# Attention of two layers as one unrolled row of steps, with one masked reading a head

## What was changed

The loop is unrolled to 128 steps and a tail. Scores of a head lie in one tensor of three adjoining banks, and DVE reads all 1444 columns in one instruction; the queries are negated, so that the reading takes a minimum, which is the exponential's bias as it is. In a step PE takes the three transpose jobs of the head two before, then the three score matmuls, then projections, then weighted values. Jobs go to DVE and ACT alternately. The bias is made on POOL instead of DVE, and a batch's output is finished inside the next batch's steps.

```diff
+LAG, TAIL = 2, 7
...
+    NS = B * H
+    widths, at = [512, 512, S2 - 1024], [0, 512, 1024]
+    U, NR, NP = 3, 4, 3
...
+    def shares(s):
+        return "vav" if s % 2 == 0 else "ava"
...
+    extras = {s: [] for s in range(NS + TAIL)}
+    for n in range(B):
+        if n < B - 1:
+            for k, h in enumerate((1, 3, 4)):
+                extras[n * H + h].append((f"K{k}", n + 1))
+            for k, h in enumerate((7, 8, 9)):
+                extras[n * H + h].append((f"V{k}", n + 1))
+            if kind == 1:
+                for k, h in enumerate((10, 11, 12)):
+                    extras[n * H + h].append((f"G{k}", n + 1))
+        extras[(n + 1) * H + 2].append(("R", n))
+        extras[(n + 1) * H + 5].append(("O", n))
...
+    for s in range(NS + TAIL):
+        if 0 <= s - LAG < NS:
+            jobs += [((s - LAG, k), e) for k, e in enumerate(shares(s - LAG))]
+        jobs += [(x, OF[x[0][0]]) for x in extras[s]]
+    ring = Ring(jobs, banks=NR)
...
+        s_ps = s_.ctx.enter_context(nc.psum_tensor(f"attn{kind}_score", [P, 3 * BANK], F32))
...
+                def take(name):
+                    m = ring.index[name]
+                    if m >= NR:
+                        prev, e = ring.jobs[m - NR]
+                        pe.wait_ge(out_of[e], ring.emptied(0, prev, e))
+                    return bank(name)
+
+                def scores(s):
+                    n, h = divmod(s, H)
+                    if s:
+                        pe.wait_ge(max_ready, s)
...
+                    for u in range(U):
+                        i_ = nc.tensor.matmul(s_ps[0:T, at[u]:at[u] + widths[u]], Qs[n % 2][:, h, :],
+                                              stack[h // 4][:, h % 4, at[u]:at[u] + widths[u]], start=True, stop=True)
                     i_.then_inc(score_full, 1)
...
+                for s in range(NS + TAIL):
+                    if 0 <= s - LAG < NS:
+                        for k in range(3):
+                            turn(s - LAG, k)
+                    if s < NS:
+                        scores(s)
+                    for name in extras[s]:
+                        extra(name)
+                    n, j = divmod(s - 6, H)
+                    if s >= 6 and j % 4 == 0 and n < B:
+                        values(n, j // 4)
...
+                for s in range(NS + TAIL):
+                    if 0 <= s - LAG < NS:
+                        turned(s - LAG)
+                    if s < NS:
+                        expo(s)
+                    for name in extras[s]:
+                        extra(name)
...
+                def masked(s):
+                    n, h = divmod(s, H)
+                    if h == 0:
+                        dve.wait_ge(bias_ready, n + 1)
+                    if s >= NP:
+                        dve.wait_ge(ring_full, ring.full(0, (s - NP, 2)))
+                    dve.wait_ge(score_full, s + 1)
+                    v.tensor_tensor_reduce(prob[:, s % NP, :], s_ps[0:T, 0:S2], bias[n % 2][:], 1.0, FLT_MAX,
+                                           ALU.add, ALU.min, nmax[:, n % 2, h:h + 1]).then_inc(max_ready, 1)
...
+                for s in range(NS + TAIL):
+                    n, h = divmod(s, H)
+                    if s < NS:
+                        masked(s)
+                    if 0 <= s - LAG < NS:
+                        turned(s - LAG)
```

More of the change, by code:

```diff
@@ L371, in before @@
         return step * (len(self.jobs) if engine == "full" else self.total[engine]) + self.start[engine]
-LAGS = (3, 2, 3, 1)
+LAG, TAIL = 2, 7
 def attention(nc, K, kind, W, ins, ctxT_dram):
[L386 to L397, removed]
+    H, G, GW = NH, 4, 4
+    NS = B * H
+    widths, at = [512, 512, S2 - 1024], [0, 512, 1024]
+    SPLITS = [(0, 482), (482, 964), (964, S2)]
+    U, NR, NP = 3, 4, 3
@@ L414, in attention @@
[L414 to L460, removed]
@@ L461, in attention, with weighted_after @@
-    first = Ring(part_a + part_b, banks=NR)
-    ring = Ring(body, first.after(), banks=NR)
+    def shares(s):
+        return "vav" if s % 2 == 0 else "ava"
+    def weighted_after(s):
+        return sum(shares(x % H).count("a") for x in range(s + 1))
+    extras = {s: [] for s in range(NS + TAIL)}
[10 more added lines that the diff above has]
+        extras[(n + 1) * H + 5].append(("O", n))
@@ L464, in attention @@
+    OF = {"K": "a", "V": "v", "G": "a", "R": "a", "O": "v"}
+    first = [(f"K{k}", 0) for k in range(3)] + [(f"V{k}", 0) for k in range(3)]
+    if kind == 1:
+        first += [(f"G{k}", 0) for k in range(3)]
+    jobs = [(x, OF[x[0][0]]) for x in first]
+    for s in range(NS + TAIL):
[3 more added lines that the diff above has]
+    ring = Ring(jobs, banks=NR)
     with Scope(nc, f"attn{kind}") as s_:
@@ L476, in attention @@
[L476 to L505, removed]
@@ L526, in attention @@
[L526 to L548, removed]
+        kT = sb("k", [P, S2])
@@ new lines, in attention @@
+        kp = sb("kparts", [P, 3, S2], BF16)
+        stack = [sb(f"stack{i}", [ROWS, 4, S2], BF16) for i in range(4)]
+        Qs = [sb(f"Q{i}", [ROWS, H, T], BF16) for i in range(2)]
+        V = [sb(f"V{i}", [KC, NC_CTX, D]) for i in range(2)]
+        bias = [sb(f"bias{i}", [T, S2]) for i in range(2)]
+        prob = sb("prob", [T, NP, S2])
+        pT = sb("pT", [KC, 2, NC_CTX, GW, T])
+        nmax, den = sb("nmax", [T, 2, H]), sb("den", [T, 2, H])
+        rden = sb("rden", [T, H * 32])
+        R, Y = sb("R", [P, GW * T]), sb("Y", [P, GW * T])
@@ new lines, in attention @@
+        upd = sb("upd", [T, D])
+        ctxT = sb("ctxT", [P, S2])
+        if kind == 1:
+            mask, Gp = sb("mask", [T, S2], I32), sb("group", [T, S2])
+            GT = [sb(f"GT{i}", [KC, NC_CTX, T]) for i in range(2)]
+        else:
+            pad, attn = sb("pad", [T, S2], U8), sb("attn", [T, S2])
+        s_ps = s_.ctx.enter_context(nc.psum_tensor(f"attn{kind}_score", [P, 3 * BANK], F32))
+        r_ps, o_ps = s_.banks("ring", NR), s_.banks("av", 1)[0]
+        ready, cleared = sem("ready"), sem("cleared")
@@ new lines, in attention, with bank, split_op @@
+        av_full, y_ready, x_done = sem("av_full"), sem("y_ready"), sem("x_done")
+        k_split, kp_stored, q_loaded = sem("k_split"), sem("kparts_stored"), sem("q_loaded")
+        weighted, pad_scaled = sem("weighted"), sem("pad_scaled")
+        stack_loaded = [sem(f"stack{i}_loaded") for i in range(4)]
+        out_of = {"a": act_out, "v": dve_out}
+        def bank(name):
+            return r_ps[ring.bank(name)]
+        def split_op(eng, g, n, done):
+            u, op = divmod(done, 4)
+            lo, hi = SPLITS[u]
+            if done == 0 and n:
+                eng.wait_ge(kp_stored, 16 * n)
+            if op == 0:
+                eng.wait_ge(act_out, ring.emptied(0, (f"K{u}", n), "a"))
+            if n * NSPLIT + done:
+                eng.wait_ge(k_split, n * NSPLIT + done)
+            x, parts = kT[:, lo:hi], [kp[:, m, lo:hi] for m in range(3)]
+            if op % 2 == 0:
+                i_ = g.tensor_copy(parts[op // 2], x)
+            else:
+                i_ = g.tensor_tensor(x if op == 1 else parts[2], x, parts[op // 2], ALU.subtract)
+            i_.then_inc(k_split, 1)
@@ L640, in _ @@
[L640 to L648 removed]
+                load_q(0)
+                load_mask(0)
+                store_parts(0)
@@ new lines, in _ @@
+                for j in range(4):
+                    load_group(0, j)
+                for n in range(B):
+                    if n + 1 < B:
+                        sp.wait_ge(ring_full, ring.full(0, ("V2", n)))
+                        if kind == 1:
+                            sp.wait_ge(ring_full, ring.full(0, ("G2", n)))
+                        load_ctx(n + 1)
+                        sp.wait_ge(bias_ready, n + 1)
+                        load_mask(n + 1)
+                        sp.wait_ge(score_full, n * H + 1)
+                        load_q(n + 1)
+                        store_parts(n + 1)
+                        for j in range(4):
+                            load_group(n + 1, j)
@@ L666, in weight @@
-                def weight(step, par, h):
-                    for name, e in t_jobs(h):
-                        if e == "a":
-                            pool.wait_ge(act_out, ring.emptied(step, name, "a"))
-                            ch = job_chunks[name[1]]
-                            x = pT[:, (h // 4) % 2, ch[0]:ch[0] + len(ch), h % 4, :]
-                            nc.gpsimd.tensor_tensor(x, x, GT[par][:, ch[0]:ch[0] + len(ch), :], ALU.mult).then_inc(weighted, 1)
-                pool.wait_ge(ready, 1)
@@ L676, in _, with weight @@
-                if not SPLIT:
-                    side(0, 0, 0)
-                with pool.Fori(0, B // 2) as i:
-                    for par in range(2):
-                        n = i * 2 + par
-                        if SPLIT:
-                            for s in steps:
-                                if kind == 1:
```

(237 more changed lines are left out.)

512 lines of the change are left out of this document (88 added, 424 removed).

## What the kernel has to compute

```python
# second layer, for each batch (third: no group_prob, another bias)
q, k, v = heads(norm(x) @ wq + bq), heads(ctx @ wk + bk), heads(ctx @ wv + bv)
logits = einsum('bhqd,bhkd->bhqk', q, k) * dh ** -0.5 + neg[:, None]   # 100 x 1444 a head
attn = softmax(logits) * group_prob[:, None]
out = merge(einsum('bhqk,bhkd->bhqd', attn, v)) @ wo + bo
x = x + tanh(g) * out
```

## The kernel as it stood

| what | us |
|---|---|
| median of 3 runs | 2644.81 (2635.74 to 2652.96) |
| profiled execution, its time / its span | 2648.1 / 2646.4 |
| second layer's attention, 992 to 1512 us | 520: PE busy 459.61, DVE 400.97, ACT 298.97, POOL 248.93 |
| third layer's attention, 1786 to 2231 us | 445: PE busy 404.50, DVE 362.72, ACT 325.99, POOL 88.57 |
| granted clock of TensorE in the two | 0.84 and 0.94 |
| masked readings in both (L960) | 783, mean 0.653 |
| exponentials in both (L888) | 261, mean 1.502 |

### Its profile

The page is one execution under the profiler, slowest core; times in us unless marked ns, Lnnn a source line. Parts: engine busy times, 40 slices in busy tenths (PEclk is TensorE's granted clock), DMA queues, the critical chain, the costliest instruction groups (busy, mean ns, idle before and its releaser), DMA issues. The chain is left out here.

```text
span 2646.4 us, 49095 instructions
## 1 busy us (share of the span) xinstructions
PE 2021.2 (76%) x15800; PEld 1472.3 (56%) x15800; DVE 1746.5 (66%) x4431; ACT 1218.4 (46%) x2101; POOL 839.7 (32%) x844
## 2 busy tenths in 40 slices
PE   3799999999998528988889813129898988695758
PEld 2455655565565317877777602117787777352536
DVE  3687777877774327778778676437787878553344
ACT  0465655665563105556555500007776767221312
POOL 0366566666665004445444400001221111000000
PEclk6899999999998757889898855558999999896979
DMA  1100000000000064435353400264344333003510
GB/s 51 46 23 12 12 23 12 14 21 20 4 1 0 17 100 123 103 92 125 91 129 98 104 1 0 59 96 107 95 121 106 102 87 82 0 0 92 139 34 7
DMA packets 85684, 155.41 MB, mean 59 GB/s; under 512 B 25788, under 2 KB 63964, under 8 KB 80288
## 3 DMA queue, kind: packets, MB, share of 16 engines
q1 hardware_dynamic: 85456, 152.43, 23.9%
HBM read 122.43 MB, written 29.97 MB: 58 GB/s over the span
## 5 line engine op out<-in xcount | busy, mean ns | idle before, releaser
L960 DVE CUSTOM_DVE_ANT_0 attn_prob<-attn_score,attn_bias 100x482 f32<-100x482 f32 (+1 forms) x783 | 500.7, 653 | 130.6 <-PE attn_score L720 102.0
L731 PEld LDWEIGHTS attn_ring<-k_ident,attn_prob 100*121 100x121 f32 (+1 forms) x3072 | 467.2, 199 | 80.2 <-issue 31.5
L731 PE MATMUL attn_ring<-k_ident,attn_prob 100*121 100x100 f32 (+1 forms) x3072 | 477.5, 281 | 13.8 <-ACT attn_prob L888 8.2
L888 ACT ACTIVATE attn_prob<-attn_prob,attn_nmax 100x1444 f32<-100x1444 f32 x261 | 391.9, 1502 | 161.1 <-DVE attn_nmax L966 161.0
L1305 POOL TENSOR_TENSOR attn_acc<-attn_acc,attn_z 121x400 f32<-121x400 f32 (+2 forms) x352 | 366.3, 1041 | 71.1 <-ACT attn_z L1464 23.9
L1342 PE MATMUL attn_score<-attn_Q,attn_kT 128*121 128x400 f32 (+2 forms) x832 | 354.9, 510 | 21.1 <-DVE attn_rm L1516 17.7
L720 PE MATMUL attn_score<-attn_stack,attn_Q 72*100 72x482 bf16 (+1 forms) x783 | 315.7, 405 | 67.6 <-issue 27.0
L1457 ACT ACTIVATE attn_z<-attn_score,attn_bias 121x400 f32<-121x400 f32 (+2 forms) x416 | 246.5, 593 | 253.9 <-PE attn_score L1342 250.7
L1353 PE MATMUL attn_av<-attn_z,attn_V 121*128 121x400 f32 (+2 forms) x832 | 356.4, 513 | 0.0
L1520 DVE SCALAR_TENSOR_TENSOR attn_rm<-attn_score,attn_bias,attn_rm 121x400 f32<-121x400 f32 (+2 forms) x384 | 242.6, 632 | 164.4 <-ACT attn_z L1457 159.9
L673 POOL TENSOR_TENSOR attn_pT<-attn_pT,attn_GT 121x400 f32<-121x400 f32 x160 | 166.0, 1045 | 320.1 <-ACT attn_pT L882 319.6
(11 more groups left out here) (450 smaller groups left out, 2726.8 us busy)
## 6 DMA issues: line engine op xcount, KB each, us to landing
attn_stack<-k SPq DMA_DIRECT2D x210, 270.8 KB
k<-attn_kparts SPq DMA_DIRECT2D x18, 1083.0 KB, 4.6
attn_ctxT<-ctxT SPq DMA_DIRECT2D x20, 722.0 KB, 9.8
attn_kT<-ctxT SPq DMA_DIRECT2D x10, 722.0 KB, 10.5
attn_V<-in_ctx SPq DMA_DIRECT2D x10, 665.5 KB
ctxT<-attn_ctxT SPq DMA_DIRECT2D x8, 722.0 KB, 3.2
attn_mask<-in_mask_BxSxS_ik SPq DMA_DIRECT2D x10, 564.1 KB
attn_group<-in_fside_BxSxS SPq DMA_DIRECT2D x10, 564.1 KB
```

The costliest lines, as they stand in the source:

```text
L731: i_ = nc.tensor.transpose(ps[0:kc, x * T:(x + 1) * T], prob[:, slot, c0:c0 + kc], ident[0:T, 0:T])
L888: nc.scalar.activation(p, p, ACT.Exp, bias=nmax[:, par, h:h + 1], accum_out=den[:, par, h:h + 1]).then_inc(prob_ready, 1)
L960: i_ = v.tensor_tensor_reduce(prob[:, slot, at[u]:at[u] + widths[u]], s_ps[m % SB][0:T, 0:widths[u]], bias[par][:, at[u]:at[u] + widths[u] ...
```

## Forecast, written ahead of the run

It took the second and third layer's attention to be bound by DVE. 256 steps of 4.15 us gave 1062 us, plus 25 for the ends, against 965: about 120 slower, so 2780 us, range 2680 to 2880.

## Measured

The edit cost 12.3% of the run time.

The kernel after takes 2965.43 us (2960.61 to 2972.05, 4 runs) against 2640.27 us for the kernel before: ratio 1.1226, 95% interval 1.1176 to 1.1275. It is 325 us slower. The forecast direction was right, the forecast 2780 us (2680 to 2880) was too small.

The account below looks back on a forecast made before the run.

Parts of the forecast that it names:

- the loop's turns: Fixed cost at each loop turn in both attentions, PE's first score matmul after it standing 9.02 us; the change removes them.
- the repeated fixed costs of a reading: DVE's score reading: two of three fixed costs go, so 1,444 elements take about 1.6 us.
- Which wait ends last: One of three transpose jobs a step always waits for DVE's first emptying, run after its reading; emptying takes 0.57 us.
- The plain step: Attention step as reading, emptying, one or two transpose groups, scores and hand-offs: 3.6 or 4.0 us, mean 3.8.
- the mean step, 4.15 us: Attention step of mean 3.8 us, plus projections and weighted values: 4.15 us, or 1062 us for 256 steps.
- some more if the clock sinks: Addition to the about 120 us loss if PE's pauses lower its clock; no size given.
- the 25 us for the ends: Added to the 1062 us of the 256 steps for the ends of the attentions: 25 us.
- "a little": Weighted values in the attention steps were said to add a little to the step; no separate size given.
- 0.4 us in nine steps: Projections, which shift the banks, add 0.4 us in about nine steps of 16.
- The other side: If bank waits end early, reading and scores alone make about 2.7 us a step, 2400 us; faster by over 1%: 0.10.

## Afterwards

### Why the direction was right and the size wrong

The main cause of the loss is a chain that the new order makes across DVE and PE: reading, first emptying, the remaining transposes, scores, next reading. Putting the scores ahead of the transposes in PE's step, and nothing else, brought the kernel from 2965.43 to 2689.25 us, 276 of the 325 us lost, and cut PE's waits for DVE's emptying from 210.9 to 0.6 us.

The prediction set out from a kernel bound by DVE. The waits of the kernel before, here in the second layer (us in total, times, longest), point to PE instead:

```profile
DVE attn_prob L960 <- PE attn_score L720: 60.3, 45, 9.2
...
PE attn_score L720 <- DVE attn_mpart L960: 6.8, 17, 3.8
```

In all DVE waited 101 us for PE there and PE 15 us for DVE; in the third layer it was 60 and 16 us. So cheaper readings relieved the engine that already waited for the other. No run tests this by itself.

- **What the change removes.** The prediction counted the loop's turns and the repeated fixed costs of a reading as gains. The readings did get cheaper, 425.5 us of DVE against 500.7. What unrolling gave by itself was not tried.
- **Which wait ends last.** The prediction said that one transpose job of a step waits for a bank that DVE empties only behind its reading. The trace shows it, and two other edits at that wait agree: emptying ahead of the reading gave 2784.4 us, and dealing the jobs so that ACT frees the bank gave 2818.53 us in one run. But the wait is not all. With the emptying moved, the transposes still stood ahead of the scores, and the kernel took 95 us more than with the scores first.
- **The plain step.** Predicted were 3.6 us with one transpose job behind the emptying and 4.0 with two. The shortest steps of the two kinds are 3.63 and 4.05 us, at the higher clock. The terms from durations were right for that clock.
- **The term that failed** is the mean step, 4.15 us, by what it takes for PE's work: transposes 0.4 or 0.8 us and scores 0.77, both from rows at TensorE's higher level, 2.4 GHz. The clock was left in half a sentence ("some more if the clock sinks"), and the forecast lies only 13 us above its own sum, 2767 us. PE's work lies on the path in every step, and the granted clock fell to 0.74 and 0.73, where it had been 0.84 and 0.94. At 1.2 GHz, two transpose jobs take 1.93 us instead of 1.08 and three score matmuls 1.41 instead of 0.77, and a step with two jobs 5.49 instead of 4.05 us. The steps measured 5.05 and 4.98 us on the mean, so 256 of them cost about 220 us more than predicted. With the 25 us for the ends, which were not needed, the two attentions took 197 us more than the sum, and the forecast fell 185 us short.
- **How much of that is the clock.** Of the miss of 0.87 us in a step, 0.1 is one long step in each layer, in which PE waited 12 us for the second batch's context. Without it the means are 4.95 and 4.88 us. If for each of the 16 heads the shortest step in the last seven batches of a layer is taken, the mean is 4.44 us in the second layer and 4.42 in the third; some heads never ran at the higher clock. So, as an estimate, some 0.5 us go with the clock and at most 0.3 with weighted values and projections, which the prediction rounded to "a little" and 0.4 us in nine steps. Steps that ran at the higher level throughout took 4.15 us on the mean in the second layer (45 of 127) and 4.01 in the third (43), which is what the prediction had; they are not the same heads as the rest. Giving PE needless transposes in its pauses raised the clock to 0.80 and 0.79 and made the kernel 30 us faster; with the chain cut it was 0.87 and 0.86. That shows the direction; the exact split stays open.
- **The other side.** The prediction's case for a faster kernel was a ring of reading and scores alone, 2.7 us a step and about 2400 us. With the scores first the plain step was indeed 2.69 us, but the kernel took 2689.25 us. Weighted values made steps of 4.2 us, and PE waited 133.4 us for the next context, whose load is queued behind the last keys of the batch. Moving that load forward as well gave 2627.4 us, ratio 0.9919 to before; moving it alone left 2948.32 us. So even without the chain the gain of this design was small here, 0.8%, with PE busy 411 of 478 us in the second layer and DVE 323.

The Trainium skill, TensorE: Matmul & The Clock Gate, section "HAM oscillation — how this bites in real kernels", describes blocks of matmuls that each start at the lower clock because PE waited for operands in between. The trace agrees in part: steps alternate between the two levels, with 0.74 on the mean, but the waits are for DVE's emptying, 2.2 us at the longest, and not for a DMA as there, and not every step starts at the lower level.

### What to carry to other kernels

When a shared buffer makes one engine's step wait for another's, write down for each wait which instruction frees it and where that instruction stands in its own engine's order. A wait that is freed behind the very instruction it feeds closes a chain, and its length is the sum of both engines' work. Once PE is on such a chain, price its part at both clock levels, since the pauses that the chain makes may bring the lower one. And when a slow step is repaired, look at what it hid: here moving a load forward gave nothing clear of the spread at 5 us a step and 62 us at a shorter one.

### What was not expected of the hardware

In the second layer the granted clock fell to 0.74, though no wait of PE for DVE's emptying was longer than 2.2 us. The busy share does not tell the clock here: PE was busy 81% of the stretch at 0.74 (524.74 of 647 us), 80% at 0.87 with the scores put ahead of the transposes (411.57 of 512 us), and 88% at 0.84 before. One thing that differs is how PE's pauses lie. In the kernel after it waited 79 times for DVE's emptying, 107.4 us in all. With the scores first it waited 73 us in seven long waits for the context and 21 us in 36 short ones for the reading. Six further transposes in 9 of 16 steps, put into those pauses, raised the clock from 0.74 to 0.80, and the kernel got faster by doing more. No run shows what length or number of pauses it takes.
